# Two PSUM banks for the weighted sum, and the two row halves of the array alternating in the query step

**Profiler page.** How to read it: one execution, slowest core, us unless ns; L and a number is a source line. 1 busy time by engine, 2 the same in 40 slices (tenths; PEclk the granted TensorE clock), 3 DMA queues, 4 the chain that set the end, 5 groups by cost and what they waited for, 6 DMA issues and landing times.

```text
span 1432.1 us, 25192 instructions
## 1 busy us (share of the span) xinstructions
PE 1195.6 (83%) x8908; PEld 763.4 (53%) x8908; DVE 1037.7 (72%) x1968; ACT 666.0 (47%) x1167; POOL 363.8 (25%) x199
## 2 busy tenths in 40 slices
PE   5784777787897588889898989898989788999997
PEld 2342444444464333445555555555555557888886
DVE  4684888888356835777777787877663547999887
ACT  3342444444244343545554545555552334555554
POOL 3132333333232300211112121223000113444443
PEclk8796999998898976999999999999999779999999
DMA  6499888777300000979686775957654002333330
GB/s 174 86 231 237 176 176 175 165 166 172 83 1 0 0 0 8 193 157 190 130 166 148 143 174 114 187 104 146 117 110 131 1 0 76 115 110 109 107 102 16
DMA packets 396637, 168.38 MB, mean 118 GB/s; under 512 B 332416, under 2 KB 390672, under 8 KB 396560
## 3 DMA queue, kind: packets, MB, share of 16 engines
q1 hardware_dynamic: 396560, 167.36, 52.3%
HBM read 85.01 MB, written 0.52 MB: 60 GB/s over the span
## 4 chain that ended last, share of the span: by engine, by line
PE 47%; DVE 31%; issue 10%; ACT 8%; SPq 3%; DMA 2%; DVEq 0%; ACTq 0%
PE PS L467 10%; DVE A L502 9%; PE PS L442 9%; DVE small L490 6%; PE PS L468 5%; DVE raw L1434 3%; ACT Pr L480 3%; PE PS L383 3%; ACT A L485 3%; PE PS L1314 3%; DVE On L545 2%; PE PS L1344 2%; DMA rawR<-ctx_dram 2%; PE PS L1325 2%; PE PS L825 2%
## 5 line engine op out<-in xcount | busy, mean ns | idle before, releaser
L502 DVE TENSOR_TENSOR A<-Pr,A 128x1024 f16<-128x1024 f32 x192 | 289.7, 1533 | 119.2 <-ACT A L485 116.8
L480 ACT ACTIVATE Pr<-PS,small 128x1024 f32<-128x1024 f32 x192 | 177.7, 926 | 233.5 <-DVE small L494 233.5
L442 PE MATMUL PS<-CX,QA 128*128 128x512 f16 (+1 forms) x1152 | 249.0, 339 | 15.6 <-ACT Pr L480 15.6
L467 PE MATMUL PS<-CR,PT 128*128 128x385 f16 (+1 forms) x624 | 182.3, 360 | 84.1 <-DVE On L545 84.1
L490 DVE TENSOR_REDUCE small<-PS 128x1 f32<-128x1024 f32 x192 | 187.8, 980 | 33.8 <-PE PS L442 33.8
L467 PE MATMUL PS<-CR,Pr 128*128 128x385 f16 (+1 forms) x624 | 160.4, 330 | 49.4 <-DVE On L545 35.2
L442 PE MATMUL PS<-CX,QB 128*128 128x512 f16 (+1 forms) x768 | 180.9, 337 | 0.0
L485 ACT CAST A<-Pr 128x1024 f16<-128x1024 f32 x192 | 165.3, 861 | 20.2 <-DMA Pr<-A 11.8
L355 POOL TENSOR_TENSOR CR<-rawR,CR 128x768 f16<-128x768 f32 (+1 forms) x48 | 94.5, 1985 | 302.7 <-DVE CR L337 302.7
L468 PE MATMUL PS<-CR,PT 128*128 128x193 f16 (+1 forms) x624 | 165.6, 265 | 0.0
L442 PEld LDWEIGHTS PS<-CX,QA 128*128 128x128 f16 (+1 forms) x1152 | 99.7, 98 | 117.7 <-issue 27.5
(11 more groups left out here) (198 smaller groups left out, 1896.7 us busy)
## 6 DMA issues: line engine op xcount, KB each, us to landing
rawR<-ctx_dram SPq DMA_DIRECT2D x16, 1152.0 KB
QA<-fn_expert_gate_up_w_dram SPq DMA_DIRECT2D x64, 256.0 KB, 2.8
raw<-ctxT_dram SPq DMA_DIRECT2D x16, 800.5 KB, 5.6
raw<-ctxT_dram SPq DMA_DIRECT2D x32, 400.2 KB, 7.4
QA<-L_ffn_expert_down_w_dram SPq DMA_DIRECT2D x64, 128.0 KB, 2.6
QB<-L_ffn_w_dram SPq DMA_DIRECT2D x2, 1024.0 KB, 9.8
PT<-A SPq DMA_TRANSPOSE x96, 4.0
Pr<-A SPq DMA_TRANSPOSE x96, 4.0
```

The source lines that it names most:

```text
L442: i = pe.matmul(PSf[:, o:o + w], q[:, u, hr, :], cx[:, c, o:o + w], start=(n == 0), stop=(n == 4))
L467: pe.matmul(pv_ps, pt[0:w, 0, t, :], cr[0:w, t, 0:2 * CD + 1], start=(t == 0), stop=False)
L480: s.activation(Pe[:, lo:hi], PSf[:, lo:hi], ACT.Exp, bias=nmax[:, s_ % 2:s_ % 2 + 1]).then_inc(L.exp, 1)
L502: v.tensor_tensor(hl[:, s_ % 2, 1, lo:hi], Pe[:, lo:hi], hl[:, s_ % 2, 0, lo:hi], ALU.subtract)\
```

**Old kernel.**

| what | value |
|---|---|
| median of 3 runs | 1434.26 us |
| the profiled execution | 1433.9 us, its span 1432.1 us |
| busy over the span | TensorE 83%, VectorE 72%, ScalarE 47%, GpSimd 25% |
| chain that ended last | TensorE 47%, VectorE 31%, issue 10%, ScalarE 8% |
| granted TensorE clock, 500 to 540 us | 0.74 |
| granted TensorE clock, 600 to 800 us | 0.97 |
| granted TensorE clock, 800 to 1000 us | 0.99 |

**Reference program.**

```python
def xattn(x, context, Wq, Wk, Wv, Wout, bout):      # HEADS = 8 or 16, DIM_HEAD = 64
    q = (x @ Wq).reshape(b, n, HEADS, DIM_HEAD)
    k = (context @ Wk).reshape(b, m, HEADS, DIM_HEAD)
    v = (context @ Wv).reshape(b, m, HEADS, DIM_HEAD)
    sim = jnp.einsum('bihd,bjhd->bhij', q, k) * SCALE
    attn = jax.nn.softmax(sim, axis=-1)
    out = jnp.einsum('bhij,bjhd->bihd', attn, v).reshape(b, n, HEADS * DIM_HEAD)
    return out @ Wout + bout
```

**Patch.** The weighted sum alternates between banks 6 and 7 and waits for the read-out of the sum two units back; the reciprocal has two places, too. The query step goes by pairs of heads: for each half c of the channels, the two heads of a pair follow each other, head 0 on rows 0 to 63 of the array and head 1 on rows 64 to 127, and the wait on the banks is per half c. The scores of the first unit stand ahead of the last pair (first layer) or the last two pairs (second layer), where they stood ahead of the last 3 or 5 heads, and VectorE takes their maximum there, not after all heads.

```diff
-        EARLY = {0: 3, B: 5}
+        EARLY = {0: 1, B: 2}
...
-            for h in range(L.heads):
-                if h == L.heads - EARLY[L.g0]:
+            for j in range(L.np):
+                if j == L.np - EARLY[L.g0]:
                     scores(pe, L, 0, 0, 0, 0)
-                j, o = h // 2, 64 * (h % 2)
                 pe.wait_ge(L.qT, j + 1)
-                if h >= 2:
-                    pe.wait_ge(L.wA, 2 * (h - 1))
-                    pe.wait_ge(L.wV, 2 * (h - 1))
                 for c in range(2):
-                    i = pe.matmul(q_bank(h, c), L.wk[o:o + 64, j, c * P:(c + 1) * P],
-                                  L.xq[o:o + 64, j, :], start=True, stop=True)
-                    i.then_inc(L.w, 1)
+                    if j:
+                        pe.wait_ge(L.wA, 4 * (j - 1) + 2 * c + 2)
+                        pe.wait_ge(L.wV, 4 * (j - 1) + 2 * c + 2)
+                    for h in range(2):
+                        i = pe.matmul(q_bank(h, c), L.wk[64 * h:64 * h + 64, j, c * P:(c + 1) * P],
+                                      L.xq[64 * h:64 * h + 64, j, :], start=True, stop=True)
+                        i.then_inc(L.w, 1)
...
         def queries_vector(v, L):
-            for h in range(L.heads):
+            for j in range(L.np):
                 for c, q6 in ((0, L.qa6), (1, L.qb6)):
...
-            unit_vector_max(v, L, 0, 0, 0)
-            unit_vector_max(v, L, 0, 0, 1)
+                if j == L.np - EARLY[L.g0] - 1:
+                    unit_vector_max(v, L, 0, 0, 0)
+                    unit_vector_max(v, L, 0, 0, 1)
...
-        pv_ps = PS[:, 7, 0:2 * CD + 1]
+        pv_banks = [PS[:, k, 0:2 * CD + 1] for k in (6, 7)]
...
-            if not isinstance(u, int) or u > 0:
-                pe.wait_ge(L.on, 2 * u)
+            pv_ps = pv_banks[s_ % 2]
+            if not isinstance(u, int) or u > 1:
+                pe.wait_ge(L.on, 2 * u - 2)
...
-            v.reciprocal(rden, pv_ps[:, CD:CD + 1]).then_inc(L.on, 1)
+            v.reciprocal(rden2[:, s_ % 2:s_ % 2 + 1], pv_banks[s_ % 2][:, CD:CD + 1]).then_inc(L.on, 1)
```

More of the change, by code:

```diff
@@ L102, in perceiver @@
         nmax = small[:, 42:44]
-        rden = small[:, 44:45]
+        rden2 = small[:, 44:46]
         mx2 = small[:, 46:48]
@@ L391, in queries_scalar @@
                 s.activation(L.xq[:, j, :], PS[:, j % 2, :], ACT.Copy, scale=0.125).then_inc(L.qT, 1)
-            for h in range(L.heads):
+            for j in range(L.np):
                 for c, q6 in ((0, L.qa6), (1, L.qb6)):
-                    s.wait_ge(L.w, 2 * h + c + 1)
-                    s.copy(q6[:, :, h // 2, 0, h % 2, :],
-                           q_bank(h, c).rearrange("p (b q) -> p b q", b=B)).then_inc(L.wA, 1)
+                    for h in range(2):
+                        s.wait_ge(L.w, 4 * j + 2 * c + h + 1)
+                        s.copy(q6[:, :, j, 0, h, :],
+                               q_bank(h, c).rearrange("p (b q) -> p b q", b=B)).then_inc(L.wA, 1)
             s.wait_ge(L.w, 2 * L.heads)
@@ L400, in queries_vector @@
         def queries_vector(v, L):
-            for h in range(L.heads):
+            for j in range(L.np):
                 for c, q6 in ((0, L.qa6), (1, L.qb6)):
[L403 to L406, removed]
-            unit_vector_max(v, L, 0, 0, 0)
-            unit_vector_max(v, L, 0, 0, 1)
+                    for h in range(2):
+                        v.wait_ge(L.wA, 4 * j + 2 * c + h + 1)
+                        v.tensor_tensor(q6[:, :, j, 1, h, :],
+                                        q_bank(h, c).rearrange("p (b q) -> p b q", b=B),
+                                        q6[:, :, j, 0, h, :], ALU.subtract).then_inc(L.wV, 1)
+                if j == L.np - EARLY[L.g0] - 1:
+                    unit_vector_max(v, L, 0, 0, 0)
+                    unit_vector_max(v, L, 0, 0, 1)
         CH = [(0, 512), (512, 512), (1024, 512), (1536, NK - 1536)]
@@ L530, in store_rest, with weigh, scale_rest @@
                 .then_inc(L.oT, 1)
-        def weigh(v, L, u):
+        def weigh(v, L, u, s_):
             v.wait_ge(L.pv, u + 1)
-            v.reciprocal(rden, pv_ps[:, CD:CD + 1]).then_inc(L.on, 1)
-        def scale_rest(s, L, u):
+            v.reciprocal(rden2[:, s_ % 2:s_ % 2 + 1], pv_banks[s_ % 2][:, CD:CD + 1]).then_inc(L.on, 1)
+        def scale_rest(s, L, u, s_):
             s.wait_ge(L.on, 2 * u + 1)
@@ L540, in scale_rest, with add_head @@
                 s.wait_ge(L.otr, u)
-            s.activation(On[:, :], pv_ps[:, CD + 1:], ACT.Copy, scale=rden).then_inc(L.osc, 1)
-        def add_head(v, L, u):
+            s.activation(On[:, :], pv_banks[s_ % 2][:, CD + 1:], ACT.Copy, scale=rden2[:, s_ % 2:s_ % 2 + 1]).then_inc(L.osc, 1)
+        def add_head(v, L, u, s_):
             v.wait_ge(L.osc, u + 1)
-            v.scalar_tensor_tensor(out=On[:, :], in0=pv_ps[:, 0:CD], scalar=rden, in1=On[:, :],
+            v.scalar_tensor_tensor(out=On[:, :], in0=pv_banks[s_ % 2][:, 0:CD], scalar=rden2[:, s_ % 2:s_ % 2 + 1], in1=On[:, :],
                                    op0=ALU.mult, op1=ALU.add).then_inc(L.on, 1)
@@ L596, in pair @@
                     if not start or s_ >= LAG + 1:
-                        scale_rest(s, L, u - LAG - 1)
+                        scale_rest(s, L, u - LAG - 1, s_ - LAG - 1)
                     if not start or s_ > 0:
@@ L604, in units_scalar @@
                 store_head(s, L, last - LAG - 1 + k)
-                scale_rest(s, L, last - LAG + k)
+                scale_rest(s, L, last - LAG + k, 1 - LAG + k)
             store_head(s, L, last)
@@ L622, in pair @@
                     if not start or s_ >= LAG + 1:
-                        weigh(v, L, u - LAG - 1)
+                        weigh(v, L, u - LAG - 1, s_ - LAG - 1)
                     if not start or s_ > 0:
@@ L626, in pair @@
                     if not start or s_ >= LAG + 1:
-                        add_head(v, L, u - LAG - 1)
+                        add_head(v, L, u - LAG - 1, s_ - LAG - 1)
                     if not start or s_ > 0:
@@ L641, in units_vector @@
             for k in range(LAG + 1):
-                weigh(v, L, end - LAG + k)
-                add_head(v, L, end - LAG + k)
+                weigh(v, L, end - LAG + k, 1 - LAG + k)
+                add_head(v, L, end - LAG + k, 1 - LAG + k)
                 store_rest(v, L, end - LAG - 1 + k)
```

**Predicted.** The prediction had the kernel swing between TensorE's loop and VectorE's, bounding the second bank's gain by VectorE's 33.8 us wait for scores. Its terms, 24 + 3 + 8 + 2 + 4 = 41 us, gave 1393 us, 8 times in 10 between 1380 and 1412.

**Effect.** The kernel now needs 3.8% less time.

The kernel went from 1433.45 us (median of 4 runs) to 1377.92 us (median of 4 runs, 1375.92 to 1380.89). The ratio is 0.9623, with a 95% interval of 0.9587 to 0.9659.

A forecast was written before the change was run, and what follows sets the result against it.

The forecast's parts named there:

- The stages that it priced: Both layers' units and query steps: 24 and 3 us for the units, 8 and 2 for pairs, 4 for early maxima.
- the term for the query step: Query steps: two heads at once save about 1.3 us a pair, about 8 us in the second layer, 2 in the first.
- The second bank: Units of both layers: it takes the wait for the late add off TensorE, 24 us in the second layer, 3 in the first.
- the 6.99 us that the forecast had: Light units without context casts: TensorE would need 7.48 - 0.49 = 6.99 us, still slightly over the rest of the loop.
- The 3 us for the first layer: First layer's units: 3 us counted of at most 6.5, since unchanged context loads and casts take much of its chain.
- the 6.5 us of idle time that was to bound it: First layer: VectorE's wait for scores before maxima, 33.8 - 27.3 = 6.5 us, as the most the second bank could add.
- the early maximum: Query steps: the first unit's maximum, 1.88 us behind the last head, moves under query work; some 2 us a layer, 4 together.
- Two heads at once: Query step: each head's two matmuls follow each other on half the rows; using both halves saves about 1.3 us a pair.
- The way to a slower kernel: Second layer's units: TensorE's clock nearer 0.9 than 0.97 to 0.99, about 1440 us; slower by over 0.2% had chance 0.02.

**Why the prediction was wrong in size, and right in direction.**

**The main cause.** The change acts in two places of each layer's cross attention: in the units (scores, softmax and weighted sum of one batch and one pair of heads) and in the query step ahead of them (each head's queries times its part of Wk, on rows 0 to 63 of the array for one head of a pair and 64 to 127 for the other). The kernel gained 55.5 us (1433.45 to 1377.92 us) from two parts that add up. The second PSUM bank for the weighted sum by itself brought 1431.09 to 1402.04 us, 29 us. The new query step by itself brought 1431.09 to 1407.57 us, 23.5 us. The forecast of 1393 us added up to a gain of 41 us. The stages that it priced gained 54.1 us in the traces, 13.1 us more: 7.0 us of that in the second layer's query step (10 us forecast, 17.0 us measured), 3.4 us in the first layer's (4 and 7.4 us) and 3.7 us in the first layer's units (3 and 6.7 us), while the second layer's units gave 1.0 us less (24 and 23.0 us). So the step that failed most is the term for the query step, sized with the low clock taken as given.

**The second bank: right in mechanism, nearly right in size.** The forecast took VectorE's idle time before the maxima of the scores as the bound of what TensorE's wait for its single bank costs: 33.8 us in the kernel, 27.3 us in the second layer's units. It counted 24 us for the second layer and 3 us for the first. In the kernel after, that idle time was 7.7 us in the whole and 6.1 us in the second layer's units, and the units were 23.0 us shorter in the second layer and 6.7 us in the first. The loop of a unit without casts went from 7.48 us to 6.79 to 7.00 us, at or below the 6.99 us that the forecast had. The 3 us for the first layer was too careful: it gained 6.7 us with the whole change and 8.3 us with the banks alone, a little more than the 6.5 us of idle time that was to bound it, so the idle time is an estimate and no strict bound. The chain that ended last now has 25% of TensorE, which had 47%, and VectorE and ScalarE set the pace of the units.

**The query step: the term that was mis-sized.** The forecast had a pair of heads save one matmul at the low clock, from 5.24 us to about 3.9 us. It took the low clock as given. As a price at the low clock that was near: in the kernel with an added wait ahead of the key matmuls and the halves in turn, the second pair's matmuls began 522.16 - 518.00 = 4.16 us behind the first's while the clock was at 0.50 (one pair only). But in the kernel after the change a pair took 3.18 us, because TensorE kept the full clock of 2.4 GHz: the second layer's step went from 45.2 us at a mean granted clock of 0.67 to 28.2 us at 1.00. These 17.0 us come apart as follows. With the maximum back behind all heads the step took 31.2 us, so 3.0 us are the early maximum. With both matmuls of one head ahead of both of the other (no turns), but the clock at 1.00, it took 31.0 us, so 2.8 us are the order of the matmuls and its waits. What is left, 17.0 - 3.0 - 2.8 = 11.2 us, is put down to the clock; it also holds the changed place of the first unit's scores, which no run undid by itself, and the split treats the parts as independent, which no single run shows. A second reading agrees in size: the order without turns took 31.0 us in a trace at full clock and 44.2 us in a trace at a mean clock of 0.62 (the latter with an added wait ahead of the step), 13.2 us apart. In the first layer's query step the mean granted clock went from 0.76 to 0.85; how much of the 7.4 us there is the clock no run separates.

**Why the clock stays up.** The runs tie it to the order of the two row halves with its waits, and not to a longer recorded busy time of TensorE. With TensorE idle for 9.9 us ahead of the key matmuls, both orders came to them at 0.5 of the clock. With the halves in turn the clock was full from 522.8 us and stayed so to the end of the step; the kernel took 1390.26 us (the traced execution 1389.43 us). With head 0's two matmuls and then head 1's, the clock was full from 519.0 us, fell to 0.5 at 522.4 us and stayed there for 27 us, at 5.24 us a pair, in a traced execution of 1407.23 us; that kernel's median was 1401.47 us.

With the halves in turn there are four traces of different kernels, and in all four the clock, once full, stayed full to the end of the step (in one it fell 1.3 us ahead of the first exponential). Without turns there are four as well, and in three the clock fell soon after the first pair. The fourth kept it: without the added idle time that kernel took 1380.8, 1386.4, 1399.9 and 1399.8 us, at mean clocks of 0.945, 0.938, 0.923 and 0.920, and the trace is of the first. So the order makes the low clock likely and not certain. Which of its two parts does it, the matmuls in turn or the waits by channel half, is open, as they were always changed together.

The Trainium skill says of this gate ("TensorE: Matmul & The Clock Gate", section "What's actually happening"): "the default state is throttled, and activity releases the throttle." The traces agree that idle time brings the clock down: the added wait ends at 0.50. They also show the clock down with TensorE recorded as busy throughout: it was recorded busy for 3.00 us in each 3 us window from 526 to 550 us before the change, at 0.50 from 526.3 us on, and for some 2.1 us in each at 1.00 after it.

**Two heads at once: they already were, where no bank held them back.** The forecast held that each head's two matmuls follow each other on one half of the rows, and that running two heads side by side would be new. In the trace before, the eight records of the second layer's first pair (two for each matmul) take 1.99 us, and they start in twos, at 521.55 and 521.57 us, then at 522.09 and 522.10 us, just as after the change (509.64 us twice, then 510.17 and 510.18 us). From the second pair on the waits for the banks part the heads: before, head 0 starts at 525.03 us and head 1 at 526.22 us, 1.19 us later. With the waits by channel half both start together, and the next pair's first half no longer waits until its head's second half has been read. At full clock the stretch of a pair's records shrinks from 3.15 us (first line, without turns) to 2.33 us (second line, with turns):

```profile
515.11 3.15 PE L383 MATMUL PS<-A,WQK 64*128 64x512 f32 x8 [0.30 <-DVE QB L406]
...
516.03 2.33 PE L383 MATMUL PS<-A,WQK 64*128 64x512 f32 x8 [0.86 <-DVE QA L406]
```

The Trainium skill, "TensorEngine Tiling (Array Packing)", section "Key Properties", says that tiles of the array can run their matmuls in parallel. The traces agree, before the change and after it, by the starts in twos. The same page says under "PSUM Bottleneck" that tiling speeds TensorE up but not the reading of PSUM. The trace agrees there too: at full clock the turns shorten a pair only from 3.44 to 3.18 us, of which VectorE's subtractions take 1.29 + 1.28 = 2.57 us.

**The early maximum.** The forecast had 2 us in each layer, the length of the maximum. It is about 3 us (31.2 against 28.2 us, and 24.9 against 22.2 us), since the first exponential no longer waits for VectorE's last subtractions either: with the maximum late, ScalarE waited 2.91 us ahead of it.

**The way to a slower kernel didn't come.** It was that TensorE, with fewer gaps, would be granted a lower clock in the units. The granted clock in the second layer's units was 0.98 before and after.

**What to carry to other kernels.**

Where an engine stands idle between two others' work, its idle time with the releaser named is a good estimate for a double buffer: 27.3 us were shown in the second layer and 23.0 us came, 6.5 us in the first and 6.7 us came. Before a term of a sum is priced at a low granted clock, ask whether the change moves the clock itself. Matmuls that use half of the array's rows are worth putting in turns over both halves, with waits that let both start together, even where the reading of PSUM sets the pace: in the second layer's query step this was worth 2.8 us at the same clock, and the clock that stayed up with it some 11 us more by the split above.

**What the runs showed of the hardware that was not expected.**

- Matmuls on 64 rows, issued two on one half and then two on the other, ran for 22 us (526.3 to 548.4 us) with no recorded gap at 0.50 of the clock. The clock came back during the float16 scores on all 128 rows that started at 548.4 us: 0.90 in the window from 553 to 556 us.
- Matmuls on the two halves start together even when the program has both matmuls of one half first (521.55 and 521.57 us), unless a wait stands between them.
- With the halves in turn, the clock stayed at 1.00 with TensorE idle for 0.9 us in every 3 us.
- One order of instructions gave times from 1380.8 to 1399.9 us, with the mean clock falling from 0.945 to 0.920. With the halves in turn and the first unit's maximum late, the times also spread, from 1377.5 to 1389.0 us at 0.946 to 0.928. A single profile shows only one such outcome: for both kernels it was the fastest execution, with the full clock in the second layer's query step (to 1.3 us ahead of its end in the second kernel).
